# Column sums of the first pass over the adjacency matrix made for four strips together instead of two

## The chip, the cores and the metric

One NeuronCore of a Trainium2 chip. The time is that of one launch on the device in microseconds, the median of several runs; one further run was recorded with the hardware profiler, and all rows below come from that one.

## What is computed

A graph layer, a Mamba-2 block, a second graph layer and a mixture of eight experts, each added to the residual `x` (4096 tokens of 128). Three passes over the 4096 x 4096 matrix `adj` carry the most work. The first pass serves both graph layers:

```python
# _L0_gnn_ref: degrees of adj, needed before its product
deg = (adj + jnp.eye(N)).sum(axis=1)
deg_inv_sqrt = deg ** (-0.5)
adj_normalized = deg_inv_sqrt[:, None] * adj * deg_inv_sqrt[None, :]
return adj_normalized @ support          # the second pass
# _L1_gnn_ref, second branch: does not depend on the tokens
ax = a @ x2
h = ax + (1.0 + eps2[0]) * ax
for i in range(3):
    h = relu(h @ W2[i].T + b2[i])
```

So for every block of 512 tokens the first pass makes two things from the same strips of `adj`: the product with `x2`, and the sums that give the degrees.

## The kernel before

**Tiling.** The 4096 tokens are 8 blocks (`NB`) of 512; of the transposed matrix each block has 16 strips (`G`), a strip being 2 x 128 rows by 512 columns in fp32, 512 KB. A strip goes through four engines: SyncE loads it into one of 8 ring slots; ScalarE writes its fp16 high half (`make_hi`, L328); VectorE writes the fp16 remainder (`make_lo`, L336); TensorE uses both halves. In the first pass the halves lie in 8 buffers, strip q in buffer q % 8 (`buffer`, L297): buffers 0 to 3 are called `halves` in the trace, 4 to 7 `union`. So strips 0 to 3 and 8 to 11 show as `halves`, 4 to 7 and 12 to 15 as `union`, and all matmuls show at the helper's line L399 (transposes at L430).

**TensorE in the first pass** (`strips0`, L434). Two strips at a time: 12 matmuls of 512 columns into `acc_ps` (the product), then 8 narrow matmuls against `ones16` into four 32-row stripes of the bank `b7` (the sums, four matmuls a strip; the four of a strip work on different column groups and start together, so a strip's sums are called a pass below). The last of them adds 2 to `split_used`. Eight such rounds (k = 0 to 7) make a block (`iter0`, L495); between rounds stands work of the block before and after: after k=0 the degrees and the first layer of the small network, after k=1 `support`, after k=2 the second layer, after k=4 the third layer, after k=6 `merge`, after k=7 the transposes for the next block (`turn`). Rounds 3 and 5 have nothing behind them.

**What the sums release.** `split_used` counts strips that TensorE is done with. ScalarE's `make_hi` for strip q waits until strip q - 8 has been counted (L326), since it overwrites that buffer. The ring slots, and with them the loads, wait for `lo_done` of VectorE alone (L286).

**Order on ScalarE** (`iter0`, L959, and the loop at L979). For block b: `mean(b-1)` (scales the finished product out of `acc_ps` into `z_t`, L923; TensorE's next block may write `acc_ps` only after it, L438), the copy of the transposes, strips 6 and 7, first layer, strips 8 to 11, second layer, strips 12 and 13, `support` (L949, L951), strips 14 and 15, third layer, and then already strips 0 to 5 of block b+1 (`LEAD0` is 6), ahead of the next turn's `mean(b)`. At the end of the pass, strips 0 and 1 of the second pass stand ahead of `mean(7)` (L983, L984).

**Order on VectorE** (`iter0`, L1351). For block b: the copy of the sums (`row_sums`, L1290), the remainder of the mean (L1312), strips 6 and 7, `degree`, strip 8, the remainder for the second layer (`layer_lo`, L1318), strip 9, statistics, `support`, strips 10 to 12, the normalised tokens of the next block (`next_apply`, L1190, four instructions; not in block 7), strip 13, the remainder for the third layer (L1318), strip 14, and so on to strip 5 of block b+1. TensorE's `mixer_layer` (L420) waits for that remainder ahead of the third of its three matmuls.

Both engines take their instructions in the order written, so that an instruction that waits holds up all behind it.

Of the kernel before, what the change touches and what calls it, by code (L numbers as in the profile page):

```python
# [74 lines left out]
def wait(eng, sem, value):  # L75

    if isinstance(value, int) and value <= 0:
        return
    eng.wait_ge(sem, value)


def build(nc, x_in, x2_in, adj_in, par_in, out):
    with ExitStack() as ctx:
# [9 lines left out]
        def sem(name):  # L93
            return ctx.enter_context(nc.semaphore(name))
# [83 lines left out]
        def pc(name, lo=0, hi=None, rows=P):  # L178
            a, b = COL[name]
            return par[0:rows, a + lo:(a + hi if hi is not None else b)]  # L180
# [51 lines left out]
        split_used = sem("split_used")  # L232
# [39 lines left out]
        def counted(ph, b, q, kinds):  # L272

            before = sum(NB * sum(k in kinds for k in KINDS[i]) for i in range(ph))
            return before + b * sum(k in kinds for k in KINDS[ph]) + sum(k in kinds for k in KINDS[ph][:q + 1])
# [21 lines left out]
        def buffer(ph, q):  # L297

            if ph == 0:
                n = q % NBUF0  # L300
                return halves[:, n] if n < NBUF else halves0[:, n - NBUF]
            return halves[:, split_index(q) % NBUF]
# [94 lines left out]
        def _(pe):  # L397
            def mm(o, l, r, start=True, stop=True, **k):
                return nc.tensor.matmul(o, l, r, start=start, stop=stop, **k)  # L399
# [34 lines left out]
            def strips0(b, q0):  # L434

                for q in (q0, q0 + 1):
                    if q == 0:
                        wait(pe, p0["z_sb"], b)  # L438
                    if isinstance(b, int) and b == 0 and q % 4 < 2:
                        pe.wait_ge(x2_lo, q // 2 + q % 2 + 1)  # L440
                    wait(pe, lo_done, counted(0, b, q, "V"))
                    hi_lo = buffer(0, q)
                    for j in range(GJ):
                        i = q * GJ + j
                        mm(acc_ps[:], feat16[:, i, 0, :], hi_lo[:, 0, j, :], start=i == 0, stop=False)
                        mm(acc_ps[:], feat16[:, i, 0, :], hi_lo[:, 1, j, :], start=False, stop=False)
                        ins = mm(acc_ps[:], feat16[:, i, 1, :], hi_lo[:, 0, j, :], start=False, stop=i == NT - 1)
                    if q == G - 1:
                        ins.then_inc(p0["acc"], 1)
                if q0 == 0:  # L450
                    wait(pe, p0["colsum"], b)
                for q in (q0, q0 + 1):
                    hi_lo = buffer(0, q)
                    for g in range(2 * GJ):
                        ins = mm(b7[32 * g:32 * (g + 1), :], ones16[:], hi_lo[:, g % 2, g // 2, :],
                                 start=q == 0, stop=q == G - 1, tile_position=(0, 32 * g))
                ins.then_inc(split_used, 2)

            def degrees(a):

                wait(pe, p0["colsum"], a + 1)
                wait(pe, p0["deg"], a)
                for c in range(C):
                    ins = mm(b5[:, c:c + 1], colsum[:, c * P:(c + 1) * P], share[:])
                ins.then_inc(p0["deg_ps"], 1)

            def turn(b):

                wait(pe, ln_norm, 4 * (b + 1))
                wait(pe, p0["xt_sb"], b)  # L470
                transposes(lambda c: xhat[:, c, :], tr_ps, C, p0["xt_ps"])

            def support(b):

                wait(pe, p0["xt_sb"], b + 1)
                wait(pe, p0["sup"], b)
                for c in range(C):
                    ins = mm(b3[:, c * D:(c + 1) * D], xhat_t[:, c * P:(c + 1) * P], pc("g0_w"))
                ins.then_inc(p0["sup_ps"], 1)

            def mlp(a, l):

                wait(pe, p0["h"], 3 * a + l)
                wait(pe, mix_hi, 3 * a + l + 1)
                mixer_layer(b2, "mlp2_w", l, 3 * a + l + 1).then_inc(p0["mlp_ps"], 1)

            def merge(a):

                wait(pe, p0["h"], 3 * a + 3)
                wait(pe, p0["mg"], a)  # L490
                for c in range(C):
                    ins = mm(b4[:, c * D:(c + 1) * D], hid[2][:, c * P:(c + 1) * P], pc("wm", D, 2 * D))
                ins.then_inc(p0["mg_ps"], 1)

            def iter0(b, before, follows):  # L495
                first = isinstance(b, int) and b == 0
                for k in range(G // 2):
                    strips0(b, 2 * k)
                    if k == 0:
                        if before:  # L500
                            degrees(b - 1)
                            pe.wait_ge(w_split, 3)
                            mlp(b - 1, 0)
                    if k == 1:
                        if first:
                            pe.wait_ge(par_loaded, 16)
                            turn(0)
                        else:
                            support(b)
                    if k == 2:  # L510
                        if first:
                            support(0)
                        if before:
                            mlp(b - 1, 1)
                    if k == 4 and before:
                        mlp(b - 1, 2)
                    if k == 6 and before:
                        merge(b - 1)
                if follows:
                    turn(b + 1)  # L520

            pe.wait_ge(consts_set, 4)
            iter0(0, False, True)

            for k in range(2):
                ins = mm(b6[:, k * P:(k + 1) * P], pc("w_out_t", k * P, (k + 1) * P), pc("w_lin"))
            ins.then_inc(prep_pe, 1)
            with pe.Fori(1, NB - 1) as b:
                iter0(b, True, True)
            iter0(NB - 1, True, False)  # L530

            pe.wait_ge(p0["z_sb"], NB)
# [1403 lines left out]
```

## Time and profile before

| | us |
|---|---|
| median of 3 runs | 1009.94 (1008.3 to 1010.64) |
| the profiled execution | 1007.13, of which 1005.5 are its span |
| TensorE busy | 944.0 (94%) |
| VectorE busy | 717.7 (71%) |
| ScalarE busy | 605.5 (60%) |
| first pass | from the start to about 273 |

The page cuts the span into 40 slices of 25 us; the first eleven are the first pass. A matmul's length in the timeline is its own (some 0.38 us, pipelined); what TensorE is charged for one is the step from its start to the next start. A group in the timeline, such as "2.75 ... x12", runs from the start of the first to the end of the last.

### The profile page before, as it was taken

The page shows a single profiled execution, that of the slowest core. Times are in us where ns is not written, and L with a number is a line of the kernel's source. Part 1 is how long each engine was busy: PE and PEld are TensorE (multiplying, and loading weights), DVE is VectorE, ACT ScalarE, POOL GpSimd, SP SyncE. Part 2 cuts the span into 40 slices and gives each one's busy share as a digit, 9 for nine tenths or more (in the row PEclk, how much of TensorE's full clock was granted, in tenths as well). Part 3 has the DMA queues.
Part 4 walks back from the last instruction along what each step waited for, and adds up shares of the span by engine and source line. Part 5 has one row for each costly group of instructions (what it writes and reads, how often), then busy time and mean ns, then how long its engine had stood idle before and what let it go on. Part 6 is the DMA issues. An engine that isn't in the chain of part 4 may idle for free.

```text
span 1005.5 us, 20350 instructions
## 1 busy us (share of the span) xinstructions
PE 944.0 (94%) x6134; PEld 510.4 (51%) x6134; DVE 717.7 (71%) x1747; ACT 605.5 (60%) x917; POOL 256.1 (25%) x299
## 2 busy tenths in 40 slices
PE   3989999999987899999999999989999999999987
PEld 1334444444443556465665646545555555555455
DVE  4878898888567587978788796766574656647366
ACT  4666777767534756657485662626483754838366
POOL 0324444345120325152442514230101001010100
PEclk9989999999999899999999999999999999999998
DMA  9999999999799686959687695746657475574400
GB/s 368 414 417 418 418 419 414 402 402 415 256 417 395 237 317 214 349 204 376 235 310 302 230 348 192 265 146 211 212 176 258 146 243 180 197 248 144 161 1 22
DMA packets 75562, 278.56 MB, mean 277 GB/s; under 512 B 8448, under 2 KB 8448, under 8 KB 75136
## 3 DMA queue, kind: packets, MB, share of 16 engines
q1 hardware_dynamic: 74304, 270.57, 72.4%
q10 hardware_dynamic: 576, 5.38, 1.3%
q0 software_dynamic: 640, 2.10, 0.5%
q8 instruction: 21, 0.34, 0.1%
q14 instruction: 21, 0.17, 0.0%
HBM read 208.80 MB, written 69.21 MB: 276 GB/s over the span
## 4 chain that ended last, share of the span: by engine, by line
PE 52%; ACT 14%; issue 13%; DMA 8%; DVE 7%; POOL 4%; SPq 1%; POOLq 0%; ACTq 0%; DVEq 0%
PE acc_ps L399 32%; PE b_ps L399 16%; DMA ring<-adj_dram 7%; ACT wide L1130 3%; ACT union L1128 3%; DVE x L1655 2%; ACT union L1139 1%; PE tr_ps L399 1%; DVE halves L336 1%; POOL union L1808 1%; ACT halves L328 1%; POOL y L1826 1%; ACT wide L1141 1%; POOL x L1818 1%; ACT L1040 1%
## 5 line engine op out<-in xcount | busy, mean ns | idle before, releaser
L336 DVE TENSOR_TENSOR halves<-ring,halves 128x1024 f16<-128x1024 f32 x128 | 157.9, 1256 | 41.2 <-ACT halves L328 40.8
L399 PE MATMUL acc_ps<-ring,feat 128*128 128x512 f16 x768 | 181.7, 379 | 3.7 <-DVE feat L1429 2.8
L328 ACT ACTIVATE halves<-ring 128x1024 f16<-128x1024 f32 x128 | 131.6, 1050 | 64.8 <-DMA ring<-adj_dram 38.0
L399 PEld LDWEIGHTS acc_ps<-ring,feat 128*128 128x128 f16 x768 | 73.2, 99 | 87.6 <-issue 13.5
L399 PE MATMUL acc_ps<-halves,feat 128*128 128x512 f16 x384 | 93.1, 394 | 16.6 <-DVE halves L336 16.0
L399 PE MATMUL acc_ps<-halves,sup 128*128 128x512 f16 x384 | 91.0, 383 | 3.4 <-DVE halves L336 3.2
L336 DVE TENSOR_TENSOR union<-ring,union 128x1024 f16<-128x1024 f32 x64 | 79.5, 1257 | 15.7 <-ACT union L328 15.6
L399 PE MATMUL acc_ps<-ring,sup 128*128 128x512 f16 x384 | 89.0, 379 | 0.0
L399 PE MATMUL acc_ps<-union,feat 128*128 128x512 f16 x384 | 88.3, 379 | 0.3 <-DVE union L336 0.3
L262 POOL TENSOR_TENSOR spare<-neg_half 128x1 f32<-128x1 f32 x40 | 55.0, 1376 | 124.0 <-DVE deg L1296 79.9
L399 PE MATMUL b_ps<-xt,par 128*128 128x512 f16 x288 | 75.0, 383 | 4.0 <-ACT wide L1130 2.5
L328 ACT ACTIVATE union<-ring 128x1024 f16<-128x1024 f32 x64 | 65.1, 1050 | 18.9 <-DMA ring<-adj_dram 15.5
L1720 POOL TENSOR_TENSOR rstd<-var,neg_half 128x4 f32<-128x4 f32 x24 | 26.2, 1093 | 194.2 <-DVE var L1185 194.2
L1655 DVE SCALAR_TENSOR_TENSOR x<-b_ps,gate,x 128x128 f32 (+1 forms) x256 | 71.5, 343 | 1.0 <-PE b_ps L399 0.6
L1626 DVE TENSOR_TENSOR union<-wide,union 128x512 f16<-128x512 f32 x64 | 44.3, 692 | 38.9 <-ACT wide L1130 38.4
L399 PEld LDWEIGHTS acc_ps<-halves,feat 128*128 128x128 f16 x384 | 37.4, 101 | 65.5 <-issue 24.6
L1856 POOL DMA_DIRECT2D out_dram<-x x8 | 5.0, 622 | 220.9 <-DVE x L1655 220.9
L399 PEld LDWEIGHTS acc_ps<-halves,sup 128*128 128x128 f16 x384 | 36.4, 98 | 47.0 <-DVE halves L336 4.6
L1128 ACT ACTIVATE union<-b_ps,bn_f,bn_s 128x512 f16<-128x512 f32 x64 | 51.8, 810 | 12.3 <-PE b_ps L399 12.1
L399 PEld LDWEIGHTS acc_ps<-union,feat 128*128 128x128 f16 x384 | 36.8, 98 | 44.0 <-issue 4.1
L399 PEld LDWEIGHTS acc_ps<-ring,sup 128*128 128x128 f16 x384 | 38.0, 101 | 38.9
L1808 POOL TENSOR_TENSOR union<-xt,cols 128x256 f32<-128x256 f32 x32 | 23.3, 729 | 119.1 <-ACT xt L1065 119.1
(234 smaller groups left out, 1752.0 us busy)
## 6 DMA issues: line engine op xcount, KB each, us to landing
ring<-adj_dram SPq DMA_DIRECT2D x192, 512.0 KB, 9.0
ring<-saved_halves SPq DMA_DIRECT2D x192, 512.0 KB, 4.9
saved_halves<-halves SPq DMA_DIRECT2D x96, 512.0 KB, 7.3
saved_halves<-union SPq DMA_DIRECT2D x32, 512.0 KB, 9.3
side<-x_dram SPq DMA_DIRECT2D x4, 512.0 KB, 6.6
out_dram<-x POOLq DMA_DIRECT2D x8, 256.0 KB, 3.8
x<-x_dram ACTq DMA_DIRECT2D x1, 1792.0 KB, 15.4
par<-par_dram ACTq DMA_DIRECT2D x1, 1666.5 KB, 10.2
```

What stands on the lines that cost most here:

```text
L262: engine.tensor_tensor(o, neg_half[:, 0:1], neg_half[:, 1:2], ALU.add)
L328: nc.scalar.activation(buffer(ph, q)[:, 0], ring[:, q % SLOTS], ACT.Copy).then_inc(hi_done, 1)
L336: dve.tensor_tensor(buffer(ph, q)[:, 1], ring[:, q % SLOTS], buffer(ph, q)[:, 0], ALU.subtract).then_inc(lo_done, 1)
L399: return nc.tensor.matmul(o, l, r, start=start, stop=stop, **k)
L1040: A(zs[:, k], bk[:], ACT.Silu).then_inc(p1["zs"], 1)
L1128: A(h16[e % 3][:, 0], src, ACT.Relu, scale=bn_s[:, e:e + 1], bias=bn_f[:, e:e + 1]).then_inc(p2["h1_hi"], 1)
L1130: A(h1[e % 2][:], src, ACT.Relu, scale=bn_s[:, e:e + 1], bias=bn_f[:, e:e + 1]).then_inc(p2["h1"], 1)
L1139: A(h2_16[k % 3][:, 0], src, ACT.Relu, scale=bn_s[:, E + k:E + k + 1], bias=bn_f[:, E + k:E + k + 1]).then_inc(p2["h2_hi"], 1)
L1626: V.tensor_tensor(h16[e % 3][:, 1], h1[e % 2][:], h16[e % 3][:, 0], ALU.subtract).then_inc(p2["h1_lo"], 1)
L1655: V.scalar_tensor_tensor(out=x[:, t0 + c, :], in0=(b2, b7)[e % 2][:, c * D:(c + 1) * D], scalar=gate[:, c, e:e + 1], in1=x[:, t0 + c, :], ...
L1720: Q.tensor_tensor(rstd[:], var[:], neg_half[:, 0:C], ALU.pow).then_inc(ln_rstd, 1)
L1808: Q.tensor_tensor(h3(xdt[i][:]), h3(xt[i][:, 0:DI]), cols[:, 1, c, :].unsqueeze(2).broadcast_to([P, NH, HD]), ALU.mult).then_inc(p1["xdt"], 1)
```

## The change

The sums leave `strips0` and become a function of their own, `sums0`, which makes them for four strips and is called after every second round. Every strip is now counted in `split_used` by itself, at the last of its own sums. The wait for the copy of the sums before goes with them.

```diff
@@ strips0
                     if q == G - 1:
                         ins.then_inc(p0["acc"], 1)
+            def sums0(b, q0):
+
                 if q0 == 0:
                     wait(pe, p0["colsum"], b)
-                for q in (q0, q0 + 1):
+                for q in range(q0, q0 + 4):
                     hi_lo = buffer(0, q)
                     for g in range(2 * GJ):
                         ins = mm(b7[32 * g:32 * (g + 1), :], ones16[:], hi_lo[:, g % 2, g // 2, :],
                                  start=q == 0, stop=q == G - 1, tile_position=(0, 32 * g))
-                ins.then_inc(split_used, 2)
+                    ins.then_inc(split_used, 1)
@@ iter0
                 for k in range(G // 2):
                     strips0(b, 2 * k)
+                    if k % 2:
+                        sums0(b, 2 * k - 2)
                     if k == 0:
```

## Rows read from the trace of the kernel before

**Rows 1.** The page, section 2: busy tenths of TensorE in 40 slices.

```profile
PE   3989999999987899999999999989999999999987
```

**Rows 2.** Chain of waits, 117 to 150 us: its summary line.

```profile
by line: PE acc_ps L399 66.0%; PE b_ps L399 31.1%; PE tr_ps L430 3.6%
```

**Rows 3.** Busy time, granted clock, DMA of four stretches (columns in the first line).

```profile
core 0: us, PE busy (x) PEld busy (x) DVE busy (x) ACT busy (x) POOL busy (x), PEclk, DMA share, GB/s
57.00:63.30 6.30, 5.93 (x17) 1.99 (x21) 3.55 (x5) 4.84 (x6) 1.27 (x5) 0.50 1.03 414
117.00:150.00 33.00, 33.00 (x213) 14.71 (x213) 28.29 (x43) 23.98 (x32) 14.38 (x11) 1.00 1.03 418
276.00:300.00 24.00, 20.95 (x105) 10.03 (x103) 15.81 (x35) 9.79 (x15) 6.13 (x10) 1.00 1.02 416
...
333.00:339.80 6.80, 6.75 (x25) 3.68 (x26) 2.34 (x3) 4.87 (x10) 1.23 (x2) 0.50 0.68 266
```

**Rows 4.** Timeline: TensorE in block 3 (start, length, what, idle before).

```profile
118.16 2.75 PE L399 MATMUL acc_ps<-halves,feat 128*128 128x512 f16 x12
...
138.20 2.75 PE L399 MATMUL acc_ps<-halves,feat 128*128 128x512 f16 x12
...
140.88 0.61 PE L399 MATMUL b_ps<-halves,ones 128*32 128x512 f16 x8
...
148.34 0.62 PE L399 MATMUL b_ps<-union,ones 128*32 128x512 f16 x8
...
148.89 0.66 PE L430 MATMUL tr_ps<-par,xhat 128*128 128x128 f32 x4
...
149.38 0.81 PE L399 MATMUL acc_ps<-halves,feat 128*128 128x512 f16 x3
```

**Rows 5.** Timeline: TensorE early in the second pass, product then narrow work.

```profile
296.07 2.76 PE L399 MATMUL acc_ps<-halves,sup 128*128 128x512 f16 x12 [0.49 <-DVE halves L336]
...
298.67 1.05 PE L399 MATMUL b_ps<-par,wide 128*128 128x128 f32 x8
```

**Rows 6.** Timeline: TensorE restarts in block 1 after a wait.

```profile
57.37 0.61 PE L399 MATMUL b_ps<-xbc,par 128*128 128x512 f16 x1 [3.95 <-DVE xbc L1312]
```

**Rows 7.** Timeline: two buffers given back, ScalarE waiting; then the mean.

```profile
141.54 1.06 ACT L328 ACTIVATE halves<-ring 128x1024 f16<-128x1024 f32 x1 [0.57 <-PE b_ps L399]
...
148.54 0.69 ACT L923 ACTIVATE z_t<-acc_ps,gain 128x512 f32<-128x512 f32 x1 [1.35 <-PE acc_ps L399]
```

**Rows 8.** Timeline: from strip 12 to the third layer in block 3.

```profile
132.42 2.00 ACT L328 ACTIVATE union<-ring 128x1024 f16<-128x1024 f32 x2
...
133.50 1.23 DVE L336 TENSOR_TENSOR union<-ring,union 128x1024 f16<-128x1024 f32 x1 [0.72 <-ACT union L328]
...
134.65 1.11 DVE L1190 TENSOR_SCALAR xhat<-x,mv,rstd 128x128 f32 x4
135.67 1.22 DVE L336 TENSOR_TENSOR union<-ring,union 128x1024 f16<-128x1024 f32 x1
...
136.81 0.68 DVE L1318 TENSOR_TENSOR xbc<-wide,xbc 128x512 f16<-128x512 f32 x1
...
137.53 0.82 PE L399 MATMUL b_ps<-xbc,par 128*128 128x512 f16 x3
```

**Rows 9.** Timeline: end of the first pass.

```profile
269.04 0.62 PE L399 MATMUL b_ps<-union,ones 128*32 128x512 f16 x8
...
269.76 2.00 ACT L328 ACTIVATE halves<-ring 128x1024 f16<-128x1024 f32 x2 [5.75 <-PE b_ps L399]
...
273.26 0.62 PE L399 MATMUL b_ps<-union,ones 128*32 128x512 f16 x8
273.37 0.69 ACT L923 ACTIVATE z_t<-acc_ps,gain 128x512 f32<-128x512 f32 x1 [1.61 <-PE acc_ps L399]
...
274.11 2.76 PE L399 MATMUL acc_ps<-halves,sup 128*128 128x512 f16 x12 [0.23 <-ACT z_t L923]
...
279.37 1.05 PE L399 MATMUL b_ps<-share,colsum 128*128 128x1 f32 x8 [2.50 <-DVE colsum L1290]
```

## The prediction, made before the changed kernel was run

> **What bounds the kernel now.** I read the page's slices first: TensorE is busy in nine tenths or more of nearly every slice, in the first pass too, apart from its start and one slice [rows 1]. A busy TensorE may still be waiting, so I went to the chain of waits for two blocks' worth of the first pass. Nothing but TensorE stands on it: two thirds product, one third narrow work and transposes [rows 2]. Two other resources come close behind, which the busy times by stretch show: DMA moves 418 GB/s there, and VectorE is busy 28.29 of 33 us [rows 3]. A block takes 149.38 - 118.16 = 31.2 us [rows 4]; it loads 16 strips and writes 8 sets of halves of 512 KB, 12.6 MB, so TensorE's pace asks for 403 GB/s. TensorE leads, DMA has some 4% to spare. Last I read the timeline of one block for the order in which ScalarE and VectorE hand over to TensorE; that is where the change acts.
>
> **What is removed.** No matmul goes; 64 rounds of sums become 32 of double length, and one entry and one exit of the narrow matmuls goes with each pair. Undisturbed, 12 product matmuls take 298.67 - 296.07 = 2.60 us, and other work follows without a gap [rows 5], so a matmul is 0.217. With sums behind them they take 140.88 - 138.20 = 2.68, and two strips' sums take 148.89 - 148.34 = 0.55 [rows 4]. An extra pass for one more strip is not in the trace. It streams 512 columns like a product matmul, so I take 0.216; its upper bound is half of 0.55, 0.275, and it cannot stream its columns faster than that, so 0.216 is also the lower bound. A round of four strips then costs 0.08 + 0.55 + 2 x 0.216 = 1.06 in place of 2 x 0.63 = 1.26: 0.20 saved (0.08 at the upper bound). The four rounds of a block that lose their sums are followed by other work either way, which rows 5 show to follow the product without a gap.
>
> TensorE is released at 57.37 in block 1 after 3.95 us of waiting [rows 6], and that wait ends by VectorE, so nothing saved earlier counts. From there three removals in block 1 and four in each of blocks 2 to 7 count, 27 x 0.20 = 5.4 us, less 0.4 for the two passes of block 1 that move from the wait to behind it: **-5.0 us**. Counting each strip adds 64 semaphore updates, on matmuls that are there anyway; I cost them at nothing, as the product matmuls with an update do not stand out.
>
> **What is added: buffers come back later.** Strips 4k and 4k+1 are given back only behind the product of 4k+2 and 4k+3. The strips themselves have room: in block 3 the low half of strip 13 ends at 135.67 + 1.22 = 136.89 [rows 8], and its product starts near 142.7, behind strip 12's. What has no room is work queued behind a strip on an engine that takes its instructions in order. The price of standing in such a queue is already in the trace: TensorE's 3.95 us at 57.37 were a wait for L1312 on VectorE [rows 6], whose code order puts it behind strips. How long a return takes: ScalarE starts 0.66 us after the first of two passes starts [rows 4, 7], so 0.44 behind the second, which carried the update; the other place gives 269.76 - 269.04 - 0.22 = 0.50 [rows 9]. I take 0.45 behind a strip's own pass, 0.66 as upper bound.
>
> *Seam of two blocks.* ScalarE has strips 4 and 5 of the next block ahead of the mean, and they need the buffers of strips 12 and 13. Today these come back before the last product; after the change at the very end. Counted from the first sums of the round: strip 4 starts at 0.45, each high half holds the engine for 2.00 - 1.05 = 0.95 [rows 8], so the mean starts at 2.35; its 0.69 [rows 7] ends at 3.04, and TensorE starts 0.05 later, as 274.11 follows 273.37 + 0.69 [rows 9]: 3.09. TensorE itself would be ready at 149.38 - 148.34 + 2 x 0.216 = 1.47 [rows 4]. A new stall of 1.6 us. Behind the mean are queued the transposes' copy and strips 6 and 7, which TensorE needs much later. Six seams (1 to 2, up to 6 to 7; in block 1 the mean stands ahead of strips 2 to 5): **+9.7 us**.
>
> *Third layer.* Strip 12 needs strip 4's buffer, now given back behind the product of strips 6 and 7 instead of ahead of it. On VectorE strip 12, the normalised tokens, strip 13 and L1318 follow each other without a gap, and the third matmul of the layer waits for L1318. Today L1318 ends at 137.49 and that matmul is due at 137.53 + 0.43 = 137.96 [rows 8]: 0.5 us of cover. After the change, from the start of the sums of strips 4 to 7: strip 12 on ScalarE at 0.45, on VectorE 1.08 later, then 1.15 to the tokens, 1.02 to strip 13, 1.14 to L1318 and 0.68 for it, each from start to start [rows 8], with 0.05 for the hand-over: 5.57. TensorE gets there after 0.98 of sums, 2.60 of product and 0.43: 4.01. A stall of 1.56 in blocks 1 to 6. In block 7 there are no next tokens, which takes 1.02 off: 0.54. Together **+9.9 us**. The two stalls don't hide each other: after the third layer both engines catch up, and the seam is set by the last sums alone.
>
> *End of the pass.* Strips 0 and 1 of the second pass stand ahead of the last mean and need strips 12 and 13 of block 7. The mean starts 0.11 behind the first sums now [rows 9], and at 2.35 then: 2.2 later. Behind it come two strips, their low halves and the copy of the sums, for which TensorE waits until 279.37 [rows 9]; all of this moves along: **+2.2 us**. SyncE's queue restarts later too, since its loads of the second pass wait for the low half of strip 0; DMA runs at 416 GB/s there [rows 3]. I cost that at nothing, as TensorE is later by as much; against it, up to 1.7 us. Within the pass SyncE's saves and loads wait for low halves that come later, but at 33.5 us a block DMA need move only 376 GB/s.
>
> **Sum.** -5.0 + 9.7 + 9.9 + 2.2 = +16.8 us. On the profiled execution that is 1007.1 + 16.8 = 1023.9; it was 2.8 below the median of the runs, 1009.94, so for a median I give 1026.7 us. Nothing later gives it back: the second pass starts when this one ends.
>
> **Rivals.** (1) *Only the switches count.* For it: TensorE alone is on the chain [rows 2], and strips are ready several us early. Then the time is 1009.9 - 5.0 = 1005 us. The Trainium skill, TensorEngine Tiling (Array Packing), Key Properties, says that changing the tiling mode drains the engine; by that rule alone the change is a pure gain, and the 0.20 us a pair [rows 4, 5] are its size here. Against it: it holds only while the mean starts within 1.42 - 0.69 = 0.7 us of the last round's start, and two high halves of 0.95 stand ahead of it. (2) *One stall only*, for instance because VectorE reaches strip 13 sooner than I think, the cover there being unequal from block to block: -5.0 + 9.7 + 2.2 = +6.9, 1017 us; with the layer's stall alone it is +4.9, 1015 us. (3) *The clock falls too.* TensorE's granted clock was 0.50 (1.2 GHz) behind the wait of 3.95 us that ended at 57.37, and again from 333.0, but it stayed at 1.00 (2.4 GHz) behind 2.50 us before 279.37 [rows 3, 6, 9]. A fall costs half of 6.3 to 6.8 us [rows 3], 3.3 us; at each of six seams that is 20 us more, 1047 us. Against it: the new stalls are shorter than any of these. (4) *No difference*: savings and stalls cancel, which needs the stalls to be a third of what I count; 1010 us.
>
> **How the numbers follow.** Both stalls 0.74, one stall 0.10, clock 0.06, switches only 0.06, no difference 0.04. The range reaches down to 1016, which takes in one stall at the seam. Upwards the slower return adds 0.21 x 14 = 3 us, the dearer pass 27 x 0.12 = 3 us, the restart of the loads 1.7: 1034. A measurement of this kernel tells about 0.2% from no change, 2 us. Faster by more than that: 0.06; within it: 0.04; slower: 0.90.
>
> **What would show it.** In the changed kernel each seam should have ScalarE's strips 4 and 5 behind a wait for `b_ps`, then L923, then TensorE waiting 1.6 us for `z_t`; each block's third layer a wait of about 1.6 us for `xbc` L1318; rounds of 16 narrow matmuls about 0.98 us long; a block 33.6 us instead of 31.2; the start of the second pass some 17 us later, and everything behind it unchanged. The Trainium skill, Perfetto Trace Analysis, Optimization Strategy, reads the same gap repeating on an engine that should be full as a lack of buffers; by that, such gaps would name the eight buffers, whereas I expect the order of ScalarE's and VectorE's queues to decide with the same eight. I would be wrong if TensorE shows no waits in blocks 2 to 6, or waits for strips (L336) themselves.

## The result and the profile after

| | before | after |
|---|---|---|
| median, us | 1009.12 (4 runs) | 1024.03 (1023.07 to 1027.38, 4 runs) |
| profiled execution, us | 1007.13 | 1024.97 |
| its span, us | 1005.5 | 1022.5 |

The ratio is 1.0162, 95% interval 1.0144 to 1.0181: slower by 14.9 us between the medians and by 17.0 us between the profiled spans. Forecast were 16.8 us on a profiled execution and a median of 1026.7 within 1016 to 1034.

In the kernel after, lines behind the change are numbered four higher: L923 is L927, L1318 is L1322, L1290 is L1294. What TensorE waited for from 57 to 290 us of the kernel after, as waiting line, what it waited for, us in total, times, longest:

```profile
PE acc_ps L399 <- ACT z_t L927: 11.2, 7, 2.1
PE b_ps L399 <- DVE xbc L1322: 9.4, 7, 1.5
PE b_ps L399 <- DVE xbc L1316: 4.7, 1, 4.7
```

The last line is block 1's old wait [rows 6]. The first two are new, apart from 0.2 us at the last mean: seven waits for the mean and seven for the remainder of the third layer, at the two places that the prediction named, and none for a strip (L336). One block's timeline shows where they stand (start, length, engine, line, what, idle before):

```profile
120.01 1.05 PE L399 MATMUL b_ps<-union,ones 128*32 128x512 f16 x16
120.46 2.00 ACT L328 ACTIVATE union<-ring 128x1024 f16<-128x1024 f32 x2 [3.25 <-PE b_ps L399]
...
122.37 0.67 ACT L927 ACTIVATE z_t<-acc_ps,gain 128x512 f32<-128x512 f32 x1
...
123.17 2.76 PE L399 MATMUL acc_ps<-halves,feat 128*128 128x512 f16 x12 [1.53 <-ACT z_t L927]
...
137.80 1.05 PE L399 MATMUL b_ps<-union,ones 128*32 128x512 f16 x16
...
138.33 2.00 ACT L328 ACTIVATE union<-ring 128x1024 f16<-128x1024 f32 x2 [1.75 <-PE b_ps L399]
...
139.42 1.23 DVE L336 TENSOR_TENSOR union<-ring,union 128x1024 f16<-128x1024 f32 x1 [0.57 <-ACT union L328]
...
140.56 1.11 DVE L1194 TENSOR_SCALAR xhat<-x,mv,rstd 128x128 f32 x4
...
141.59 1.22 DVE L336 TENSOR_TENSOR union<-ring,union 128x1024 f16<-128x1024 f32 x1
...
142.72 0.69 DVE L1322 TENSOR_TENSOR xbc<-wide,xbc 128x512 f16<-128x512 f32 x1
...
143.47 0.39 PE L399 MATMUL b_ps<-xbc,par 128*128 128x512 f16 x1 [1.49 <-DVE xbc L1322]
...
153.53 1.05 PE L399 MATMUL b_ps<-union,ones 128*32 128x512 f16 x16
```

Read it in two pieces. The seam: the last round of block 2 starts its 16 narrow matmuls at 120.01; ScalarE has waited 3.25 us for a buffer and makes strips 4 and 5 from 120.46; only then comes the mean at 122.37, and TensorE goes on at 123.17 after 1.53 us of idle time. The third layer: the round of strips 4 to 7 starts at 137.80, ScalarE gets strip 12's buffer at 138.33, VectorE does strip 12, tokens, strip 13 and L1322 one behind the other, and the third matmul runs at 143.47 after 1.49 us of idle time. From 120.01 to 153.53 the block takes 33.52 us, before it took 31.2 [rows 4].

The same stretch by busy time, granted clock and DMA, and the start of the second pass (columns as in [rows 3]):

```profile
117.00:150.00 33.00, 29.98 (x195) 13.98 (x194) 25.66 (x40) 21.66 (x30) 10.08 (x11) 1.00 0.99 377
276.00:300.00 24.00, 18.98 (x107) 9.09 (x107) 11.11 (x12) 9.63 (x13) 6.02 (x9) 0.89 0.59 219
300.00:332.90 32.90, 28.64 (x128) 13.21 (x127) 20.98 (x54) 13.18 (x20) 5.47 (x5) 0.91 1.00 393
```

DMA moves 377 GB/s where it moved 418 [rows 3], since TensorE asks for less. The granted clock at the start of the second pass is 0.89 and 0.91 on the mean, where it was 1.00 in the first of these stretches before [rows 3]. The same clock times lie some 15.5 us earlier in the work than before, so from 276 to 289 us this row shows the end of the first pass; more on the second pass below.

The end of the first pass in the kernel after, timeline:

```profile
286.51 1.05 PE L399 MATMUL b_ps<-union,ones 128*32 128x512 f16 x16
287.01 2.00 ACT L328 ACTIVATE halves<-ring 128x1024 f16<-128x1024 f32 x2 [8.37 <-issue]
...
288.92 0.67 ACT L927 ACTIVATE z_t<-acc_ps,gain 128x512 f32<-128x512 f32 x1
...
289.64 2.76 PE L399 MATMUL acc_ps<-halves,sup 128*128 128x512 f16 x12 [2.09 <-ACT z_t L927]
...
294.90 1.86 PE L399 MATMUL b_ps<-share,colsum 128*128 128x1 f32 x8 [2.50 <-DVE colsum L1294]
```

It answers to [rows 9]: the mean started 0.11 us behind the round before, here 2.41, and the matmuls that wait for the copy of the sums come at 294.90 in place of 279.37, 15.5 us later.

### The profile page after: what moved, and what is told of

Same layout as the page of the kernel before. It is cut to its first block, busy times and chain, and to the rows that moved or that the text cites. A ratio compares the mean times of both kernels' runs of the same rounds, so it can differ in the third digit from the quotient of the medians.

```text
span 1022.5 us, 20350 instructions
## 1 busy us (share of the span) xinstructions
PE 942.9 (92%) x6134; PEld 517.3 (51%) x6134; DVE 716.2 (70%) x1747; ACT 603.2 (59%) x917; POOL 230.0 (22%) x299
## 4 chain that ended last, share of the span: by engine, by line
PE 46%; ACT 17%; issue 16%; DVE 9%; DMA 6%; POOL 4%; SPq 0%; ACTq 0%; POOLq 0%; DVEq 0%
PE acc_ps L399 29%; PE b_ps L399 14%; DMA ring<-adj_dram 6%; ACT wide L1134 3%; ACT union L1132 3%; DVE x L1659 2%; ACT union L328 2%; ACT union L1143 1%; ACT halves L328 1%; DVE union L336 1%; DVE xhat L1194 1%; PE tr_ps L399 1%; POOL union L1812 1%; POOL y L1830 1%; ACT wide L1145 1%
## 5 line engine op out<-in xcount | busy, mean ns | idle before, releaser
L336 DVE TENSOR_TENSOR halves<-ring,halves 128x1024 f16<-128x1024 f32 x128 | 157.2, 1257 | 59.3 <-ACT halves L328 59.1
L399 PE MATMUL acc_ps<-halves,sup 128*128 128x512 f16 x384 | 94.1, 393 | 5.3 <-DVE halves L336 3.2
L336 DVE TENSOR_TENSOR union<-ring,union 128x1024 f16<-128x1024 f32 x64 | 78.3, 1241 | 17.6 <-ACT union L328 16.8
L262 POOL TENSOR_TENSOR spare<-neg_half 128x1 f32<-128x1 f32 x40 | 36.1, 903 | 157.1 <-DVE deg L1300 111.5
L1134 ACT ACTIVATE wide<-b_ps,bn_f,bn_s 128x512 f32<-128x512 f32 x64 | 52.3, 817 | 0.0
```

Of the source, the lines that this page charges most:

```text
L262: engine.tensor_tensor(o, neg_half[:, 0:1], neg_half[:, 1:2], ALU.add)
L336: dve.tensor_tensor(buffer(ph, q)[:, 1], ring[:, q % SLOTS], buffer(ph, q)[:, 0], ALU.subtract).then_inc(lo_done, 1)
L1134: A(h1[e % 2][:], src, ACT.Relu, scale=bn_s[:, e:e + 1], bias=bn_f[:, e:e + 1]).then_inc(p2["h1"], 1)
```

## The experiments

Two theories were to be told apart. The *queue theory* is the prediction's: the buffers come back later, and what suffers is work that stands behind a strip in the order of ScalarE or VectorE. The *buffer theory*: eight buffers held for four strips at a time are too few, and the stall would move rather than go when the order is changed. Beside them stood the rival that only the switches of the array count. The kernel before, run beside them, had medians of 1007.4 (first four) and 1007.1 us (last four); changes below are taken from the ratios.

### Late return alone (r1_late_return)

On the kernel before:

```diff
-                ins.then_inc(split_used, 2)
+                if q0 // 2 % 2:
+                    ins.then_inc(split_used, 4)
```

> The kernel before with its sums two strips at a time, but the buffers of four strips given back together at the second round, so the late return without the longer rounds. Queue theory: at a seam strip 4 starts 0.22 + 0.45 behind the first sums, TensorE may go on at 3.31 and is itself ready at 1.04, a stall of 2.3 us, six times; at the third layer 5.79 against 4.21, 1.6 us six times and 0.6 once; 2.5 us at the end of the pass: +26 us, about 1035. Theory that only the switches of the array count: no switch is removed, so as before, 1009. Theory that eight buffers are too few: slower too, but with TensorE waiting for strips (L336), not for z_t and xbc.

Measured: 1040.08 us, ratio 1.0348 (1.0309 to 1.0386), 35 us slower by the ratio. Its waits of TensorE, 57 to 290 us:

```profile
PE acc_ps L399 <- ACT z_t L924: 13.0, 6, 2.2
PE b_ps L399 <- DVE xbc L1319: 8.9, 6, 1.5
```

The six seams wait 2.17 us each (2.3 were expected), the third layer 1.49 (1.6). So the late return by itself makes both stalls, with the sums otherwise as before: the rival that only the switches count is out. The time came out some 9 us above the expectation. The timeline and the busy times (columns as in [rows 3]) show where most of that lies:

```profile
124.71 4.45 PE L399 MATMUL acc_ps<-halves,feat 128*128 128x512 f16 x12 [2.17 <-ACT z_t L924]
```

```profile
90.00:123.00 33.00, 31.05 (x196) 13.54 (x194) 23.92 (x38) 20.04 (x28) 10.09 (x11) 1.00 1.00 388
125.20:128.50 3.30, 3.30 (x9) 1.15 (x8) 3.19 (x5) 2.48 (x4) 0.00 (x0) 0.50 1.03 320
128.60:160.00 31.40, 29.38 (x188) 12.81 (x186) 20.67 (x34) 17.68 (x24) 10.09 (x11) 1.00 0.89 343
```

Behind the seam's wait of 2.17 us, 12 product matmuls took 4.45 us in place of 2.75 [rows 4], at a granted clock of 0.50, the 1.2 GHz level. The clock fell like this at four of the six seams, 1.7 us each time, and at the last mean too. In the changed kernel, whose waits there are 1.53 us, it fell at none of the six. This is the prediction's third rival, at a wait 0.6 us longer than the change makes, and at 1.7 us a fall where the prediction priced 3.3.

### The order at the seam (r2_seam_order)

On the changed kernel; `LEAD1` is 4, for the blocks from 2 on:

```diff
-                make_hi(act, 0, b + 1, 0, LEAD0)
+                make_hi(act, 0, b + 1, 0, LEAD1)
...
-                make_lo(dve, 0, b + 1, 0, LEAD0 - 2)
+                make_lo(dve, 0, b + 1, 0, LEAD1)
                 merged(b - 1)
-                make_lo(dve, 0, b + 1, LEAD0 - 2, LEAD0)
```

Strips 4 and 5 then come at the head of the next turn, in the loops that did strips 6 and 7.

> The changed kernel with strips 4 and 5 of the next block moved behind the mean on ScalarE and behind the copy of the sums and the mean's remainder on VectorE (blocks 2 to 7; the same eight buffers, the same late return). Queue theory: the mean starts 0.1 us behind the round's first sums and the six seam stalls of 1.53 go, 9.2 us: about 1015; the waits for xbc at the third layer stay at 1.5 us. Theory that eight buffers are too few: the stall moves to strips 4 and 5 (L336) and the time stays at 1024.

Measured: 1013.56 us, ratio 1.0062 (1.0037 to 1.0087). Against the change's 1.0162 that is 10.1 us won, known to some 3 us by the two intervals; 9.2 were expected. Waits of TensorE, and its timeline at a seam:

```profile
PE b_ps L399 <- DVE xbc L1322: 9.4, 7, 1.5
...
PE acc_ps L399 <- ACT z_t L927: 2.1, 1, 2.1
```

```profile
118.48 1.05 PE L399 MATMUL b_ps<-union,ones 128*32 128x512 f16 x16
118.68 0.69 ACT L927 ACTIVATE z_t<-acc_ps,gain 128x512 f32<-128x512 f32 x1 [3.00 <-PE acc_ps L399]
...
119.95 2.75 PE L399 MATMUL acc_ps<-halves,feat 128*128 128x512 f16 x12
```

The mean starts 0.20 us behind the round's first sums, TensorE goes on at 1.47, the very time that the prediction gave it without a stall. The one wait for the mean that is left is the end of the pass; no strip is waited for. The buffer theory falls here.

### The order at the third layer (r3_layer_order)

On the changed kernel:

```diff
-                make_lo(dve, 0, b, 10, 13)
+                make_lo(dve, 0, b, 10, 12)
+                layer_lo(b - 1, 1)
+                make_lo(dve, 0, b, 12, 13)
                 if follows:
                     next_apply(b + 1)
-                make_lo(dve, 0, b, 13, 14)
-                layer_lo(b - 1, 1)
-                make_lo(dve, 0, b, 14, 15)
+                make_lo(dve, 0, b, 13, 15)
```

> The changed kernel with the remainder for the third layer moved on VectorE ahead of strip 12, so that it no longer stands behind strips 12 and 13. Queue theory: the six waits of 1.5 us and the one of 0.4 go, 9.4 us: about 1015; the waits for z_t at the seams stay at 1.5 us. Buffer theory: 1024, with the wait moved to strips (L336).

Measured: 1014.13 us, ratio 1.0066 (1.004 to 1.0092): 9.7 us won, 9.4 expected. Waits of TensorE:

```profile
PE acc_ps L399 <- ACT z_t L927: 11.2, 7, 2.1
```

The waits for L1322 are gone from the list, those for the mean are as they were.

### Both orders (r4_both_orders), and the control on the kernel before (r5_before_both_orders)

The two diffs above together, once on the changed kernel and once on the kernel before.

> The changed kernel with both moves. Queue theory: both stalls go, 9.2 + 9.4 us, about 1005, under the kernel before by the switches saved (some 5 us, less the 2 us that the end of the pass still loses). Buffer theory: near 1024. If the two stalls hide each other, less than the sum of the two single gains is won.

> The kernel before with the two moves of order alone, its sums still two strips at a time: the control for the run with both moves on the changed kernel. Queue theory: the kernel before has no wait at either place, so the moves alone win nothing, within 0.2% of the kernel before, and what the changed kernel with both moves wins over it is the switches saved, 4 to 5 us. Rival: the moves themselves are what wins, and this kernel is as fast as that one.

Measured: 1003.75 us, ratio 0.9964 (0.9948 to 0.9981), for the changed kernel with both; 1005.47 us, ratio 0.999 (0.9974 to 1.0007), for the kernel before with both. The single gains, 10.1 and 9.7 us, add up to 19.8, and both together win 19.9: the stalls were two, and did not hide each other. The moves win nothing that can be told from noise where nothing waits. With both orders the changed kernel is under the kernel before (0.9964). Against its control r5 it is 2.6 us under by the two ratios, less than the 4 to 5 expected; their intervals overlap, and the end of the pass still loses its 2.3 us here, so this pair alone does not settle what the longer rounds are worth.

### The end of the pass (r6_all, r7_before_all, r8_relax_only)

Strip k of the second pass (k under 4) goes to the buffer that strip 8 + k of the last block had, but its wait counted four strips more. The wait is cut to what the buffer needs:

```diff
-                wait(act, split_used, counted(ph, b, q, "V") - (NBUF0 if ph == 0 else NBUF))
+                early = ph == 1 and isinstance(b, int) and b == 0 and q < NBUF
+                wait(act, split_used, counted(ph, b, q, "V") - (NBUF0 if ph == 0 or early else NBUF))
```

r8 is the changed kernel with this alone, r6 with both orders as well, r7 the kernel before with all three edits.

> The changed kernel with the shorter wait at the start of the second pass alone. Queue theory: the last wait for z_t (2.09 us) goes, the two stalls in the blocks stay at 1.5 us each: 2 us under the changed kernel. If the fall of the clock behind that wait is what makes the second pass longer by more than the first pass handed on, 3 to 4 us under it.

> The changed kernel with both moves, and with strips 0 to 3 of the second pass waiting only for strips 8 to 11 of the last block, which had their buffers, instead of four strips more. Queue theory: the last mean no longer stands behind a late return, 2.2 us at the end of the pass go, and with them the wait for z_t there; 2 us under the run with both moves, and up to 2 more if the granted clock no longer falls at the start of the second pass.

> The kernel before with both moves and the shorter wait at the start of the second pass: control for the run before it in this list. Queue theory: nothing waits there in the kernel before, so no change beyond 0.2%, or a gain under 2 us if the earlier first strips let the loads of the second pass start sooner.

Measured: r8 1019.22 us, ratio 1.011 (1.0082 to 1.0138), 5.2 us under the change, where 2 or 3 to 4 were expected, but known only to some 3 us; r6 998.75 us, ratio 0.9925 (0.9899 to 0.995); r7 1006.54 us, ratio 0.9995 (0.9979 to 1.0012). In r8 the waits for the mean are six instead of seven, and the ones in the blocks stay:

```profile
PE b_ps L400 <- DVE xbc L1323: 9.3, 7, 1.5
PE acc_ps L400 <- ACT z_t L928: 9.1, 6, 1.6
```

r6 is the version that beats both kernels: 7.0 us under its control r7 by the ratios, whose intervals lie apart. Its busy times for five blocks, from mean to mean:

```profile
84.40:114.60 30.20, 30.20 (x205) 14.62 (x201) 26.66 (x40) 22.54 (x30) 8.57 (x11) 1.00 1.03 419
114.60:144.70 30.10, 30.10 (x201) 14.54 (x197) 26.37 (x40) 22.46 (x29) 8.05 (x11) 1.00 1.03 418
144.70:175.20 30.50, 30.50 (x209) 14.77 (x205) 26.97 (x39) 22.63 (x29) 9.36 (x11) 1.00 1.03 419
...
205.80:236.40 30.60, 30.44 (x202) 14.63 (x199) 27.13 (x39) 22.53 (x30) 9.09 (x11) 1.00 1.03 419
```

The mean is ScalarE's and comes later from block to block, which stretches the later rows. What a block costs TensorE is the step between the first products of two blocks in its timeline:

```profile
115.82 2.75 PE L400 MATMUL acc_ps<-halves,feat 128*128 128x512 f16 x12
...
145.99 2.75 PE L400 MATMUL acc_ps<-halves,feat 128*128 128x512 f16 x12
...
206.64 2.76 PE L400 MATMUL acc_ps<-halves,feat 128*128 128x512 f16 x12 [0.16 <-ACT z_t L928]
```

That is 30.17 us where TensorE waits for nothing: 1.05 us less than the 31.22 before [rows 4]. r5, which has both orders but not the longer rounds, takes 31.23 (116.69 to 147.92), so the gain is that of the rounds. The two blocks up to 206.64 take 60.65, some 0.3 us more, all of it at the last seam, where TensorE waits for the mean again. DMA moves 418 to 419 GB/s in all five blocks, no more than it moved before [rows 3], and ScalarE's waits from 145 to 240 us have loads at their head:

```profile
ACT halves L329 <- DMA ring<-adj_dram: 10.2, 8, 1.5
...
ACT union L329 <- DMA ring<-adj_dram: 4.9, 5, 1.4
```

So DMA is what is next late: the strips that stand ahead of the mean wait for their loads. That this makes the 0.3 us is read from these rows, and no run gave DMA less to move.

## Why the prediction was right, and which of its terms missed

**What bounds the kernel.** TensorE's chain led with DMA close behind, as r6 shows from the other side: with TensorE's block cut by 1.05 us, the later blocks of r6 have ScalarE waiting for loads.

**Savings.** Here the term was too small. Forecast were 0.20 us a removed round, 0.8 a block and 5.0 in all; r6's blocks show 1.05. The 16 narrow matmuls run as foreseen (0.98 us in the round at 137.80, up to the next product at 138.78). What I missed is that fp32 work behind sums is dearer than behind a product. Timeline of the kernel before, `merge` behind sums, and of the kernel after, `merge` behind the product:

```profile
144.67 1.16 PE L399 MATMUL b_ps<-par,wide 128*128 128x128 f32 x8
...
145.66 2.75 PE L399 MATMUL acc_ps<-union,feat 128*128 128x512 f16 x12
```

```profile
149.96 1.05 PE L399 MATMUL b_ps<-par,wide 128*128 128x128 f32 x8
...
150.85 2.75 PE L399 MATMUL acc_ps<-union,feat 128*128 128x512 f16 x12
```

0.99 against 0.89 us from start to start. At [rows 5] I looked only at the step into such work behind a product, not at the step out of it. The degrees show the same, 0.92 us before and 0.81 after, and the two make up 0.2 of the 0.25 us a block that the forecast was short. The drain that the Trainium skill (TensorEngine Tiling (Array Packing), Key Properties) gives for a change of mode is thus paid in the changed kernel less often. The shorter steps here agree with it, though no run shows that the drain is what the 0.1 us are. r6 against r7 shows the gain by itself, 7.0 us; alone it would have made the change faster, and r1 shows what that leaves out.

**Seam.** Forecast: mean 2.35 us behind the round, TensorE 3.09, stall 1.61. Measured: 2.36, 3.16 and 1.53 as the profile counts idle time. Counted from start to start, as the forecast was, the stall is 3.16 - 1.47 = 1.69, since r2 shows TensorE going on at 1.47 without it. The rule of reading was right: two high halves of 0.95 and a return of 0.45 (120.46 - 120.01). Only the hand-over from the mean was longer, 0.13 us (123.17 - 122.37 - 0.67) in place of 0.05.

**Third layer.** Forecast 5.57 us behind the round and a stall of 1.56; measured 143.47 - 137.80 = 5.67 and 1.49 of idle time, or 5.67 - 4.01 = 1.66 from start to start. The return to ScalarE took 0.53 here (138.33 - 137.80), not 0.45. In block 7 the idle time is some 0.5 us (9.4 less six times 1.49), where 0.54 was forecast.

**End of the pass.** Forecast 2.2 us; the mean there is 2.41 - 0.11 = 2.3 later, and r8 takes it away again.

**Sum.** Up to the degrees of block 7 the change costs 294.90 - 279.37 = 15.5 us, against 16.8. From start to start a block adds up: 30.17 as in r6, plus 1.69 and 1.66, is the 33.52 measured. Over the pass the stalls and the later end make some 23 us (six times 1.69 and 1.66, 0.6 and 2.3) against the 21.8 forecast, so some 7.5 were saved against 5.0. The two misses pull in opposite directions, and that the sum came within 1.3 us is in part luck.

**"Nothing later gives it back."** The first mean of the third pass, timeline of before and of after:

```profile
669.49 0.69 ACT L1100 ACTIVATE z_t<-acc_ps,gain 128x512 f32<-128x512 f32 x1 [2.98 <-PE acc_ps L399]
```

```profile
687.69 0.69 ACT L1104 ACTIVATE z_t<-acc_ps,gain 128x512 f32<-128x512 f32 x1 [2.98 <-PE acc_ps L399]
```

is 18.2 us later, so in these two executions the second pass lost 2.7 us more than it was handed, and the third won back 1.2 (the span ends 17.0 later). So "everything behind it unchanged" missed for this pair of profiles, but nothing shows that the change does it. Two things stand at the start of the pass. The granted clock is lower (0.89 and 0.91 above), behind a wait of 2.09 us for the mean and one of 2.50 for the copy of the sums; before, only the second was there. And the loads restart later. SyncE's first issue that waited for a strip of the second pass, before and after:

```profile
272.10 0.34 SPq L355 DMA_DIRECT2D saved_halves<-halves  x1
```

```profile
289.35 0.34 SPq L355 DMA_DIRECT2D saved_halves<-halves  x1
```

That is 17.25 us, 1.7 more than TensorE's 15.5: the term that the prediction costed at nothing, with 1.7 as its bound. But r2 keeps all of this, the second pass, both waits, a clock of 0.50 behind them and the late restart (279.40, as far ahead of the next line as in the changed kernel). Its matmuls for the copy of the sums and its first mean of the third pass:

```profile
284.95 1.82 PE L399 MATMUL b_ps<-share,colsum 128*128 128x1 f32 x8 [2.50 <-DVE colsum L1294]
```

```profile
674.80 0.69 ACT L1104 ACTIVATE z_t<-acc_ps,gain 128x512 f32<-128x512 f32 x1 [2.98 <-PE acc_ps L399]
```

lie 389.9 us apart, and r3's 390.4; in the kernel before it is 390.1 and in the changed kernel 392.8. So the same second pass differs by 2.9 us from one profiled execution to another, as much as is to be explained. Nor does the clock need the two waits in a row: in r5 it fell behind the wait for the copy alone (0.62 on the mean from 278 to 282 us). By the medians the change costs 14.9 us, with an interval from 14.5 to 18.3, which neither needs these 2.7 us nor rules them out.

r8, without the first of the two waits, has 0.93 and 0.95 in the stretches where the change has 0.89 and 0.91, and is 5.2 us faster, of which the mean itself explains 2.3:

```profile
276.00:300.00 24.00, 21.64 (x123) 9.87 (x121) 14.61 (x15) 11.99 (x18) 6.95 (x12) 0.93 0.91 352
300.00:332.90 32.90, 28.34 (x132) 13.59 (x130) 18.51 (x53) 12.22 (x15) 3.56 (x3) 0.95 0.93 339
```

Its edit also lets SyncE restart at 281.54 in place of 289.35, so it does not hold the clock apart from the loads; how much of the rest is whose, and how much is scatter, stays open.

**Rivals.** Only the switches: out by r1. One stall only: out, both are there, and r2 and r3 each take one away. The clock: not at the seams of the change, but in r1 at half the price. No difference: out; its condition was also worked out wrongly, since with the 2.2 us at the end of the pass the stalls would have to be a seventh of what was counted (2.8 of 19.6), not a third. Perfetto Trace Analysis in the Trainium skill (Optimization Strategy) lets a repeating gap mean too few buffers; here the same eight buffers leave no idle stretch above 0.24 us in blocks 2 to 7 once the order is changed (r4, r6), so order is enough. No run had more buffers, so whether these would hide the stalls too is not shown.

## What to carry to other kernels

Before letting a consumer hold its buffers longer, list what stands behind the producer's next wait in each in-order queue, not only how far ahead the producer is: here strips were ready some six microseconds early, and the loss came through a mean and a remainder that shared a queue with them. A batch that is worth 1 us and costs 3 is turned into a gain by moving the two urgent instructions ahead of the strips that wait, at no cost elsewhere that r5 can tell from noise. And price a removed switch on both sides, into the next work and out of it.

## What the runs showed that I had not expected

fp32 matmuls behind the narrow column-group matmuls take 0.1 us longer as a group than behind full-width ones (0.99 against 0.89 us). A wait of TensorE of 2.17 us was followed by the 1.2 GHz level at four of six seams in r1, while 1.53 us at the same place was followed by none in six in the changed kernel; the price was 1.7 us each time. The length of the wait did not decide alone, as two of r1's six seams show. And DMA, with 4% to spare before, came to hold TensorE up, by 0.3 us at a seam as r6's rows are read, as soon as 3% of a block were saved.
